# Mamba layer of a hybrid kernel: which engine fills the states of which passes, two additions moved to VectorE, and the steps of a unit in a new order

## The chip, the cores and the metric

The kernel runs on one core of a Trainium2 chip. The metric is the device time of one execution in microseconds, as the median of three runs. A core has five engines, each with an instruction stream of its own, that meet only at semaphores: TensorE (PE in the profile; its weight loads are PEld), VectorE (DVE), ScalarE (ACT), GpSimd (POOL) and SyncE (SP), which only issues transfers here.

## The reference

The input is 32 sequences of 256 tokens of 128 channels. Four layers follow each other, each with a layer norm ahead of it and a residual addition behind it: a linear attention, a gated feed-forward layer, a Mamba layer and the feed-forward layer again. The change is in the Mamba layer alone:

```python
xc, z = split(x @ W_in)                       # 2 x 256 channels, in two halves of 128
xc = silu(causal_conv(xc, 4 taps) + conv_b)
B = (xc @ W_xproj)[..., 16:]                  # 16 values per token
delta = softplus(xc @ W_dt + b_dt)
s_t = exp(delta * A) * s_(t-1) + delta * xc * B_t      # 256 channels x 16 states
y_t = sum over the states of s_t * B_t, plus Dp * xc
out = (y * silu(z)) @ W_out
```

All data is fp32.

## The kernel before

`x_res` holds all of x in SBUF (the on-chip memory with 128 partitions). The Mamba layer takes it in 16 **units** of two sequences (512 tokens, u). A unit has two halves h of 128 channels with 16 states each; a **pass** k (0 to 15) handles two states of a half (g = 0, 1), so passes 0 to 7 are half 0 and passes 8 to 15 half 1. All engines run the same written-out loop over u and k, each with its own steps, and wait on counters. A pass goes through these steps:

- `exps` (ScalarE): decay = exp(delta * A), one activation for each g, into one of `ND = 3` PSUM slots. The activation of scan n waits until scan n - 3 is done, and ScalarE runs it one pass ahead.
- `drive` (VectorE or GpSimd): states = dx * B for both g, 1024 elements. VectorE reads dx from a PSUM copy (`ps_dx`, filled by `copy_dx`, one half at a time), GpSimd from SBUF. VectorE drives two passes ahead of its scan.
- `scan` (VectorE): two scans of 512 elements, in place in `states`, decay from PSUM.
- for a **plain** pass (2, 3, 6, 7, 10, 11, 14, 15; `READS`): `read` (GpSimd) multiplies the states by B, and `total` (TensorE) adds them to `ps_y` with eight matmuls, two passes behind.
- for an **interleaved** pass (0, 1, 4, 5, 8, 9, 12, 13): two passes share a **quad** (`LIFTED`) whose four rows are interleaved, so an element of a row lies 16 bytes from the next. Here a quad takes four turns t: `lift` (TensorE) transposes 512 elements into the one bank `ps_st`, `copy_lift` (ScalarE) copies them to one of two SBUF buffers, and `multiply` (TensorE) adds their product with B to `ps_y`.

`states` has eight slots, so `drive` of pass k waits until pass k - 8 has been summed or lifted (`await_slot`). Beside the passes, the steps that prepare unit u + 1 or u + 2 and finish unit u - 1 stand at fixed k in each engine's loop: `vector_stats`, `gpsimd_rstd`, `scalar_normalise`, `transpose`, `copy_xt` (layer norm), `z_matrix`, `copy_z`, `conv`, `silu` (two function-table loads around three activations), `b_matrix`, `take_b`, `spread_b` (SyncE: B goes to DRAM and comes back broadcast), `mask_b`, `dt_matrix`, `softplus_dt`, `sum_delta`, `copy_delta`, `take_dx`, `copy_dx`, and `take_y`, `skip_term`, `turn_y`, `copy_y`, `project_out`, `copy_out`. The matmul results of these steps share two banks, `bank_a` and `bank_b`. Two sums are made on TensorE: `sum_delta` adds ln(1 + exp(-|.|)) to the bank by an identity matmul and `copy_delta` copies it out; `project_out` adds x by an identity matmul and `copy_out` copies the result to `x_res`.

Before, VectorE drives the interleaved passes and GpSimd the plain ones (`POOL_DRIVES`, and `POOL_PLAN`, which says at which k GpSimd drives which pass). The four turns of a quad take two passes: at k0 + 2 and k0 + 3 TensorE lifts two each, and ScalarE copies two in each of those passes.

## Time and profile before

| | |
|---|---|
| median of 3 runs | 1422.81 us (1422.48 to 1423.54) |
| the profiled execution, its own time | 1417.86 us |
| span of its trace, first to last instruction | 1416.1 us |
| busy share of the span | PE 79%, PEld 53%, DVE 85%, ACT 67%, POOL 72% |
| mean granted TensorE clock | 0.932 |

All times in rows are microseconds unless marked ns. "Busy" is time in which an engine executes; what stands in brackets or behind the second bar is idle time of that engine ahead of the instructions, and the instruction that ended it ("<-"). `L974` is line 974 of the kernel. The trace follows one execution, which took 4.95 us less than the median of the runs.

### The profile page before, as it was taken

How to read it: one execution, taken by the hardware profiler on the slowest of the kernel's cores; microseconds unless marked ns; L12 is line 12 of the kernel's file. 1: busy time of each engine (PE TensorE's matmuls, PEld its weight loads, DVE VectorE, ACT ScalarE, POOL GpSimd, SP SyncE). 2: the span in 40 equal slices, each digit the busy share in tenths (PEclk: the TensorE clock that was granted, in tenths of full speed). 3: DMA queues.
4: the chain of work that ended last, by engine and by line, in shares of the span. 5: the costliest groups of instructions: out<-in, count | busy, mean ns of one | idle time of the engine just before them, and what ended most of it. 6: DMA issues, size and time to landing. Idle time of an engine off the chain costs nothing. (4 is left out here: it accounts for less than half of the span.)

```text
span 1416.1 us, 22493 instructions
## 1 busy us (share of the span) xinstructions
PE 1120.6 (79%) x7360; PEld 751.3 (53%) x7360; DVE 1205.2 (85%) x1628; ACT 949.6 (67%) x1701; POOL 1012.8 (72%) x771
## 2 busy tenths in 40 slices
PE   5998999597777877778787788878778787776778
PEld 3776766474444545545454454546455454544556
DVE  4999999884588989888888988889898898989788
ACT  3444444484676776877677686867868687685486
POOL 5878878692566767676775867776686677767686
PEclk9999999798889999999999998999999998997989
DMA  4000000000330320303023030311303032130002
GB/s 166 2 0 0 0 0 0 1 2 0 134 136 1 134 114 22 135 1 135 31 105 135 1 135 0 136 63 73 135 1 135 1 135 94 43 135 1 1 23 97
DMA packets 20994, 87.35 MB, mean 62 GB/s; under 512 B 4896, under 2 KB 5664, under 8 KB 12576
## 3 DMA queue, kind: packets, MB, share of 16 engines
q1 hardware_dynamic: 20896, 86.10, 15.4%
q8 instruction: 55, 0.90, 0.3%
q14 instruction: 43, 0.35, 0.1%
HBM read 81.37 MB, written 4.72 MB: 61 GB/s over the span
## 5 line engine op out<-in xcount | busy, mean ns | idle before, releaser
L974 DVE TENSOR_TENSOR_SCAN mamba_states<-mamba_decay,mamba_states 128x512 f32<-128x512 f32 x512 | 587.3, 1209 | 71.6 <-ACT mamba_decay L1284 71.5
L923 POOL TENSOR_TENSOR mamba_states<-mamba_states,mamba_b_all 128x1024 f32<-128x1024 f32 x128 | 305.0, 2383 | 274.2 <-DVE mamba_states L974 257.6
L1284 ACT ACTIVATE mamba_decay<-mamba_delta,mamba_a_neg 128x510 f32<-128x510 f32 x512 | 345.6, 688 | 158.2 <-DVE mamba_states L974 157.8
L962 DVE TENSOR_TENSOR mamba_states<-mamba_ps_dx,mamba_b_all 128x1024 f32<-128x1024 f32 x128 | 260.5, 2036 | 58.4 <-ACT mamba_ps_dx L1265 58.4
L917 POOL TENSOR_TENSOR mamba_states<-mamba_dx,mamba_b_all 128x1024 f32<-128x1024 f32 x128 | 304.0, 2375 | 0.1
L1082 PE MATMUL mamba_ps_st<-ident,mamba_states 128*128 128x128 f32 x1024 | 169.0, 290 | 134.3 <-ACT mamba_lifted_st L1276 121.5
L1082 PEld LDWEIGHTS mamba_ps_st<-ident,mamba_states 128*128 128x128 f32 x1024 | 114.9, 146 | 195.0 <-DVE mamba_states L974 101.2
L1276 ACT COPY mamba_lifted_st<-mamba_ps_st 128x512 f32<-128x512 f32 x256 | 149.1, 582 | 73.9 <-PE mamba_ps_st L1082 73.5
L1007 PE MATMUL mamba_ps_y<-ident,mamba_states 128*128 128x128 f32 x1024 | 157.5, 308 | 4.4 <-POOL mamba_states L923 4.3
L625 PE MATMUL att_ps_sum<-att_kv,att_triangle 128*128 128x288 f32 x512 | 142.0, 410 | 18.1 <-POOL att_kv L495 17.3
L1007 PEld LDWEIGHTS mamba_ps_y<-ident,mamba_states 128*128 128x128 f32 x1024 | 136.6, 161 | 35.3 <-issue 25.5
L495 POOL TENSOR_TENSOR att_kv<-att_qk,att_v_one 128x1152 f32<-128x1152 f32 x64 | 137.8, 2174 | 8.9 <-DVE att_qk L538 7.6
L1007 PE MATMUL mamba_ps_y<-mamba_lifted_st,mamba_b_diag 128*32 128x128 f32 x2048 | 105.7, 293 | 22.4 <-ACT mamba_lifted_st L1276 22.4
L625 PEld LDWEIGHTS att_ps_sum<-att_kv,att_triangle 128*128 128x128 f32 x512 | 91.3, 190 | 49.5 <-POOL att_kv L495 21.7
L1007 PEld LDWEIGHTS mamba_ps_y<-mamba_lifted_st,mamba_b_diag 128*32 128x32 f32 x2048 | 42.8, 110 | 111.5 <-issue 68.2
L556 DVE TENSOR_REDUCE att_num_den<-att_prod 128x144 f32<-128x1152 f32 x64 | 91.0, 1423 | 12.3 <-ACT att_prod L719 11.2
L547 DVE TENSOR_TENSOR att_prod<-att_ps_sum,att_qk 128x576 f32<-128x576 f32 x128 | 94.4, 737 | 5.2 <-PE att_ps_sum L625 5.1
L377 ACT ACTIVATE ffn_xn<-x_res,ffn_shift,ffn_rstd 128x128 f32<-128x128 f32 x128 | 52.7, 484 | 17.6 <-POOL ffn_shift L247 17.6
L1004 PE MATMUL mamba_bank_b<-mamba_xt,conv_w 128*128 128x512 f32 x128 | 59.9, 592 | 0.0
L158 ACT ACTIVATE att_xn<-x_res,att_shift,att_rstd 128x128 f32 (+1 forms) x64 | 26.3, 482 | 49.9 <-POOL att_shift L149 49.9
L1004 PE MATMUL mamba_ps_t<-mamba_xt,conv_w 128*128 128x512 f32 x128 | 58.1, 596 | 0.0
L901 POOL TENSOR_TENSOR mamba_dx<-mamba_delta,mamba_xc 128x1024 f32<-128x1024 f32 x16 | 38.2, 2386 | 23.4 <-ACT mamba_delta L1256 23.4
(141 smaller groups left out, 1881.8 us busy)
## 6 DMA issues: line engine op xcount, KB each, us to landing
mamba_b_all<-b_rows SPq DMA_DIRECT2D x64, 1024.0 KB, 8.1
mamba_b_diag<-b_rows SPq DMA_DIRECT2D x128, 64.0 KB, 8.3
out_x<-x_res SPq DMA_DIRECT2D x16, 256.0 KB, 2.0
x_res<-in_x SPq DMA_DIRECT2D x1, 3584.0 KB, 13.7
x_res<-in_x SPq DMA_DIRECT2D x1, 512.0 KB, 3.8
conv_w<-in_conv_w SPq DMA_DIRECT2D x1, 512.0 KB, 4.0
b_rows<-mamba_b_t SPq DMA_DIRECT2D x16, 32.0 KB, 1.6
w_in<-in_W_in SPq DMA_DIRECT2D x1, 256.0 KB, 9.2
```

Of the source, the lines that this page charges most:

```text
L495: nc.gpsimd.tensor_tensor(kv[:, s, t], k.broadcast_to([P, H, HE, HD]), v.broadcast_to([P, H, HE, HD]), ALU.mult).then_inc(kv_ready, 1)
L547: nc.vector.tensor_tensor(out, sums, q.unsqueeze(3).broadcast_to([P, NBK, HB, HE, HD]), ALU.mult).then_inc(prod_ready, 1)
L625: op = nc.tensor.matmul(ps_sum[:, n % 2, b, 0:BC], triangle[:], kv[:, s, t, h:h + HB].rearrange("p h e d -> p (h e d)"), start=True, stop= ...
L917: nc.gpsimd.tensor_tensor(pair(k), dx[:, u % 2, h, :].unsqueeze(1).broadcast_to([P, GS, UC]), b_all[:, u % 2, GS * j:GS * (j + 1), :], ALU ...
L923: nc.gpsimd.tensor_tensor(states[:, k % NSC], states[:, k % NSC], b_all[:, u % 2, GS * j:GS * (j + 1), :], ALU.mult).then_inc(read_out, 1)
L962: nc.vector.tensor_tensor(pair(k), ps_dx[:].unsqueeze(1).broadcast_to([P, GS, UC]), b_all[:, u % 2, GS * j:GS * (j + 1), :], ALU.mult).the ...
L974: nc.vector.tensor_tensor_scan(flat, decay[:, n % ND].rearrange("p s t -> p (s t)"), flat, 0.0, ALU.mult, ALU.add).then_inc(scanned, 1)
L1004: return nc.tensor.matmul(out, lhsT, rhs, start=start, stop=stop)
L1007: return nc.tensor.matmul(out, lhsT, rhs, start=start, stop=stop, is_transpose=turned, skip_group_check=True)
L1082: op = nc.tensor.transpose(ps_st[:, b * P:(b + 1) * P], quad(k)[:, c0:c0 + P], consts["ident"][:])
L1276: nc.scalar.copy(lifted_st[:, s % 2, :], ps_st[:]).then_inc(lift_copied, 1)
L1284: nc.scalar.activation(decay[:, n % ND, :, 1:SEQ], seqs(delta[:, u % 2, h, :])[:, :, 1:SEQ], ACT.Exp, scale=a_neg[:, h, GS * j + g:GS * j ...
```

## The change

The roles are swapped: GpSimd drives the interleaved passes, in pairs two or three passes ahead, and VectorE drives the plain ones. `sum_delta` and `copy_delta` become one addition on VectorE (`take_delta`), the identity matmul of `project_out` and `copy_out` become another (`add_out`). A quad's four turns take four passes: one lift, one copy and one multiplication in each. The other steps get new places in the loops. The core of the diff:

```diff
-    POOL_DRIVES = (2, 3, 6, 7, 10, 11, 14, 15)
-    POOL_PLAN = {0: (3,), 3: (6,), 4: (7,), 7: (10,), 8: (11,), 11: (14,), 13: (15,), 15: (NI + 2,)}
+    POOL_DRIVES = (0, 1, 4, 5, 8, 9, 12, 13)
+    POOL_PLAN = {2: (4, 5), 6: (8, 9), 10: (12, 13), 14: (NI, NI + 1)}
...
             take_dx(0)
-            drive(0, 2)
+            drive(0, 0)
+            drive(0, 1)
...
                         mask_b(u)
-                    if k == 5 and u + 2 < NU:
+                    if k == 4 and u + 2 < NU:
                         front.gpsimd_rstd(pool, u + 2)
-                    if k == 12 and u + 1 < NU:
+                    if k == 10 and u + 1 < NU:
                         take_dx(u + 1)
                     if k in READS:
                         read(u, k)
...
+            def take_delta(u, h):
+                bank = (bank_b, bank_a)[h]
+                dve.wait_ge(dt_ln, DI * u + h + 1)
+                nc.vector.tensor_tensor(delta[:, u % 2, h, :], bank[:], dt_ln1p[:, h, :],
+                                        ALU.add).then_inc(delta_ready, 1)
...
             def take_y(u, h):
 
                 dve.wait_ge(summed, reads_to(u, h * NJ + NJ - 1))
+                dve.wait_ge(multiplied, TU * (NQ * u + NQ // DI * (h + 1)))
                 dve.wait_ge(gate_ready, u + 1)
                 after(dve, y_turned, DI * u + h)
                 nc.vector.tensor_tensor(y_gated[:], ps_y[:], z_gate[:, u % NZ, h, :], ALU.mult).then_inc(y_taken, 1)
...
+            def add_out(u):
+                dve.wait_ge(out_ready, u + 1)
+                nc.vector.tensor_tensor(x_res[:, u, :], bank_b[:], x_res[:, u, :], ALU.add).then_inc(x_ready, 1)
+
+            take_delta(0, 0)
+            take_delta(0, 1)
...
                 for k in range(NI):
-                    if k == 2 and u > 0:
+                    if k == 4 and u > 0:
                         take_y(u - 1, 1)
-                    if k == 10:
+                    if k == 12:
                         take_y(u, 0)
                     if k + 2 in DVE_DRIVES:
                         drive(u, k + 2)
-                    if k + 2 - NI in DVE_DRIVES and u + 1 < NU:
+                    if k + 2 - NI in DVE_DRIVES and nxt:
                         drive(u + 1, k + 2 - NI)
                     scan(u, k)
-                    if k == 0 and u + 2 < NU:
+                    if k == 3 and u + 2 < NU:
                         front.vector_stats(dve, u + 2)
+                    if k == 6 and nxt:
+                        take_delta(u + 1, 0)
+                    if k == 8 and nxt:
+                        take_delta(u + 1, 1)
+                    if k == 10 and u > 0:
+                        add_out(u - 1)
             take_y(NU - 1, 1)
+            add_out(NU - 1)
...
@@ -1043,18 +1063,11 @@
                 bank, sem = ((bank_b, dt0_ready), (bank_a, dt1_ready))[h]
                 if h == 0:
                     pe.wait_ge(xc_ready, u + 1)
-                    after(pe, y_copied, DI * (u - 1))
...
-            def sum_delta(u, h):
-
-                bank = (bank_b, bank_a)[h]
-                pe.wait_ge(dt_ln, DI * u + h + 1)
-                add(bank[:], consts["ident"][:], dt_ln1p[:, h, :], stop=True).then_inc(delta_summed, 1)
...
                 pe.wait_ge(y_taken, DI * u + h + 1)
                 if h == 0:
                     after(pe, x_ready, u)
-                else:
-                    pe.wait_ge(xc_ready, min(u + 3, NU))
+                elif u + 2 < NU:
+                    pe.wait_ge(delta_ready, DI * (u + 2) + 1)
...
             def project_out(u):
                 pe.wait_ge(y_copied, DI * (u + 1))
-                pe.wait_ge(delta_ready, min(DI * (u + 2) + 1, DI * NU))
-                add(bank_b[:], consts["ident"][:], x_res[:, u, :], start=True)
                 for j in range(TU):
                     for h in range(DI):
-                        op = add(bank_b[:, j * P:(j + 1) * P], y_t[:, h, j * P:(j + 1) * P], w_out[:, h, :],
-                                 stop=h == DI - 1)
+                        op = mm(bank_b[:, j * P:(j + 1) * P], y_t[:, h, j * P:(j + 1) * P], w_out[:, h, :],
+                                h == 0, h == DI - 1)
                 op.then_inc(out_ready, 1)
...
                 for k in range(NI):
-                    if k % NJ == 2:
+                    if k % NJ == 4:
                         skip_term(u, k // NJ)
...
                     for q, k0 in enumerate(LIFTED):
-                        if k == k0 + 2:
-                            lift(u, q, 0)
-                            lift(u, q, 1)
-                        if k == k0 + 3:
-                            multiply(u, q, 0)
-                            lift(u, q, 2)
-                            multiply(u, q, 1)
-                            lift(u, q, 3)
-                        if k == (k0 + 4) % NI and (u > 0 or k0 + 4 < NI):
-                            multiply(u - (k0 + 4) // NI, q, 2)
-                            multiply(u - (k0 + 4) // NI, q, 3)
-                    if k == 8 and nxt:
-                        sum_delta(u + 1, 0)
-                    if k == 10 and nxt:
-                        sum_delta(u + 1, 1)
+                        v, t = divmod(u * NI + k - k0 - 4, NI)
+                        if v >= 0 and t < TU:
+                            multiply(v, q, t)
                     v, j = (u, k - LAG) if k >= LAG else (u - 1, k + NI - LAG)
                     if v >= 0 and j in READS:
                         total(v, j)
                     if k == 0 and nxt:
                         conv(u + 1, 1, (2, 3))
-                    if k == 4 and u > 0:
+                    if k == 4 and nxt:
+                        b_matrix(u + 1)
+                    if k == 4 and nxt:
+                        dt_matrix(u + 1, 0)
+                    if k == 6 and nxt:
+                        dt_matrix(u + 1, 1)
+                    if k == 7 and u > 0:
                         turn_y(u - 1, 1)
-                    if k == 5 and nxt:
-                        b_matrix(u + 1)
-                    if k == 6 and nxt:
-                        dt_matrix(u + 1, 0)
-                    if k == 7 and nxt:
-                        dt_matrix(u + 1, 1)
                     if k == 9 and u > 0:
                         project_out(u - 1)
-                    if k == 11 and nxt2:
+                    if k == 10 and nxt2:
                         transpose(u + 2)
-                    if k == 12:
-                        turn_y(u, 0)
                     if k == 12 and nxt2:
                         z_matrix(u + 2, 0)
-                    if k == 13 and nxt2:
+                    if k == 13:
+                        turn_y(u, 0)
+                    if k == 14 and nxt2:
                         z_matrix(u + 2, 1)
                     if k == 14 and nxt2:
                         conv(u + 2, 0)
                     if k == 15 and nxt2:
                         conv(u + 2, 1, (0, 1))
-
-            multiply(NU - 1, NQ - 1, 2)
-            multiply(NU - 1, NQ - 1, 3)
+                    for q, k0 in enumerate(LIFTED):
+                        v, t = divmod(u * NI + k - k0 - 2, NI)
+                        if v >= 0 and t < TU:
+                            lift(v, q, t)
+
             for k in range(NI - LAG, NI):
                 total(NU - 1, k)
+            for k in range(NI - LIFTED[-1], NI - LIFTED[-1] + TU):
+                if 0 <= k - 4 < TU:
+                    multiply(NU - 1, NQ - 1, k - 4)
+                if 0 <= k - 2 < TU:
+                    lift(NU - 1, NQ - 1, k - 2)
             turn_y(NU - 1, 1)
             project_out(NU - 1)
...
                 act.wait_ge(ready, u + 1)
-                after(act, delta_summed, DI * (u - 1) + h + 1)
+                after(act, delta_ready, DI * (u - 1) + h + 1)
...
-            def copy_delta(u, h):
-
-                bank = (bank_b, bank_a)[h]
-                act.wait_ge(delta_summed, DI * u + h + 1)
-                nc.scalar.copy(delta[:, u % 2, h, :], bank[:]).then_inc(delta_ready, 1)
-
-            def copy_out(u):
-                act.wait_ge(out_ready, u + 1)
-                nc.scalar.copy(x_res[:, u, :], bank_b[:]).then_inc(x_ready, 1)
...
                         for q, k0 in enumerate(LIFTED):
-                            if k == k0 + 2:
-                                copy_lift(u, q, g)
-                            if k == k0 + 3:
-                                copy_lift(u, q, GS + g)
-                    if k == 3 and nxt:
+                            v, t = divmod(u * NI + k - k0 - 3, NI)
+                            if g == 0 and v >= 0 and t < TU:
+                                copy_lift(v, q, t)
+                    if k == 2 and nxt:
                         silu(u + 1)
-                    if k == 4 and u > 0:
+                    if k == 4 and nxt:
+                        take_b(u + 1)
+                    if k == 5 and nxt:
+                        softplus_dt(u + 1, 0)
+                    if k == 6:
+                        copy_dx(u, 1)
+                    if k == 7 and nxt:
+                        softplus_dt(u + 1, 1)
+                    if k == 8 and u > 0:
                         copy_y(u - 1, 1)
-                    if k == 5:
-                        copy_dx(u, 1)
-                    if k == 6 and nxt:
-                        take_b(u + 1)
-                    if k == 7 and nxt:
-                        softplus_dt(u + 1, 0)
-                    if k == 8 and nxt:
...
-                        copy_delta(u + 1, 0)
-                    if k == 9 and nxt:
-                        softplus_dt(u + 1, 1)
                     if k == 9 and nxt2:
                         front.scalar_normalise(act, u + 2)
-                    if k == 10 and nxt:
-                        copy_delta(u + 1, 1)
-                    if k == 10 and u > 0:
-                        copy_out(u - 1)
-                    if k == 12 and nxt2:
+                    if k == 11 and nxt2:
                         copy_xt(u + 2)
-                    if k == 12:
-                        copy_y(u, 0)
                     if k == 13 and nxt2:
                         copy_z(u + 2, 0)
-                    if k == 14 and nxt2:
+                    if k == 13:
+                        copy_y(u, 0)
+                    if k == 14 and nxt:
+                        copy_dx(u + 1, 0)
+                    if k == 15 and nxt2:
                         copy_z(u + 2, 1)
-                    if k == 13 and nxt:
-                        copy_dx(u + 1, 0)
+            for t in range(max(0, NI - LIFTED[-1] - 3), TU):
+                copy_lift(NU - 1, NQ - 1, t)
             copy_y(NU - 1, 1)
-            copy_out(NU - 1)
```

## Rows read from the trace of the kernel before

**Rows 1.** VectorE's timeline, one unit: start us, us, instruction, count [idle before <-releaser].
```profile
800.42 0.82 DVE L127 BATCH_NORM_STATS2 mamba_stats<-x_res 128x6 f32<-128x128 f32 x4
...
803.96 0.67 DVE L982 TENSOR_TENSOR mamba_y_gated<-mamba_ps_y,mamba_z_gate 128x512 f32<-128x512 f32 x1
...
804.54 2.03 DVE L962 TENSOR_TENSOR mamba_states<-mamba_ps_dx,mamba_b_all 128x1024 f32<-128x1024 f32 x1
...
806.41 2.31 DVE L974 TENSOR_TENSOR_SCAN mamba_states<-mamba_decay,mamba_states 128x512 f32<-128x512 f32 x2
...
860.83 0.84 DVE L127 BATCH_NORM_STATS2 mamba_stats<-x_res 128x6 f32<-128x128 f32 x4
```

**Rows 2.** Groups by line, VectorE: count | busy us, mean ns | idle before.
```profile
L974 DVE TENSOR_TENSOR_SCAN mamba_states<-mamba_decay,mamba_states 128x512 f32<-128x512 f32 x512 | 587.3, 1209 | 71.6 <-ACT mamba_decay L1284 71.5
...
L962 DVE TENSOR_TENSOR mamba_states<-mamba_ps_dx,mamba_b_all 128x1024 f32<-128x1024 f32 x128 | 260.5, 2036 | 58.4 <-ACT mamba_ps_dx L1265 58.4
...
L556 DVE TENSOR_REDUCE att_num_den<-att_prod 128x144 f32<-128x1296 f32 x32 | 48.1, 1503 | 12.3 <-ACT att_prod L719 11.2
...
L556 DVE TENSOR_REDUCE att_num_den<-att_prod 128x144 f32<-128x1152 f32 x32 | 42.9, 1342 | 0.0
...
L982 DVE TENSOR_TENSOR mamba_y_gated<-mamba_ps_y,mamba_z_gate 128x512 f32<-128x512 f32 x32 | 21.8, 680 | 18.7 <-PE mamba_ps_y L1007 18.7
```

**Rows 3.** Line of the scans: ns min/median/max, first and last start.
```profile
L974 DVE TENSOR_TENSOR_SCAN mamba_states<-mamba_decay,mamba_states x512: 1178/1200/1284, 369.7 to 1335.1; 128x512 f32<-128x512 f32 x171
```

**Rows 4.** VectorE's timeline, unit from 860.8 us: where it sat idle.
```profile
878.82 2.34 DVE L974 TENSOR_TENSOR_SCAN mamba_states<-mamba_decay,mamba_states 128x512 f32<-128x512 f32 x2 [3.53 <-ACT mamba_decay L1284]
...
893.12 2.34 DVE L974 TENSOR_TENSOR_SCAN mamba_states<-mamba_decay,mamba_states 128x512 f32<-128x512 f32 x2 [1.06 <-ACT mamba_decay L1284]
...
897.08 0.69 DVE L982 TENSOR_TENSOR mamba_y_gated<-mamba_ps_y,mamba_z_gate 128x512 f32<-128x512 f32 x1 [1.61 <-PE mamba_ps_y L1007]
```

**Rows 5.** ScalarE's timeline: a copy and the silu step; then one softplus.
```profile
812.37 0.58 ACT L1276 COPY mamba_lifted_st<-mamba_ps_st 128x512 f32<-128x512 f32 x1
...
812.96 1.28 ACT L1220 ACT_TABLE_LOAD   x1
...
817.78 1.30 ACT L1284 ACTIVATE mamba_decay<-mamba_delta,mamba_a_neg 128x510 f32<-128x510 f32 x2
...
829.62 0.69 ACT L1245 ACTIVATE mamba_dt_ln1p<-mamba_bank_b,b_dt 128x512 f32<-128x512 f32 x1
...
832.11 1.28 ACT L1284 ACTIVATE mamba_decay<-mamba_delta,mamba_a_neg 128x510 f32<-128x510 f32 x2
```

**Rows 6.** Groups by line, GpSimd.
```profile
L923 POOL TENSOR_TENSOR mamba_states<-mamba_states,mamba_b_all 128x1024 f32<-128x1024 f32 x128 | 305.0, 2383 | 274.2 <-DVE mamba_states L974 257.6 <-DMA mamba_b_all<-b_rows 16.6
...
L917 POOL TENSOR_TENSOR mamba_states<-mamba_dx,mamba_b_all 128x1024 f32<-128x1024 f32 x128 | 304.0, 2375 | 0.1
...
L908 POOL TENSOR_TENSOR mamba_b_diag<-mamba_b_diag,mamba_same_t 128x512 f32<-128x512 f32 x32 | 40.3, 1288 | 0.0
...
L146 POOL TENSOR_TENSOR mamba_rstd<-mamba_var_eps,neg_half 128x4 f32<-128x4 f32 x16 | 16.1, 1008 | 3.6 <-ACT mamba_xn L158 1.5
```

**Rows 7.** TensorE's timeline of matmuls, end of a unit.
```profile
849.23 1.06 PE L1004 MATMUL mamba_bank_b<-w_in,mamba_xt 128*128 128x128 f32 x8
...
850.12 0.60 PE L1082 MATMUL mamba_ps_st<-ident,mamba_states 128*128 128x128 f32 x4
...
852.10 3.60 PE L1004 MATMUL mamba_ps_t<-mamba_xt,conv_w 128*128 128x512 f32 x8
```

**Rows 8.** Busy us of each engine in two stretches; then granted clock, DMA.
```profile
815.00:820.00 5.00, 4.33 (x14) 2.71 (x15) 1.48 (x3) 4.97 (x7) 4.66 (x6) 0.50 0.00 0
...
850.00:855.00 5.00, 4.09 (x18) 2.30 (x17) 4.61 (x4) 3.00 (x6) 2.14 (x2) 1.00 0.00 0
```

**Rows 9.** Two waits: engine line <- releaser: us in total, times, longest.
```profile
PE mamba_ps_st L1082 <- ACT mamba_lifted_st L1276: 121.5, 157, 2.7
...
DVE mamba_states L962 <- ACT mamba_ps_dx L1265: 58.4, 32, 27.7
```

More of the change, by code:

```diff
@@ L832, in mamba_layer @@
         (xt_ready, z0_ready, z1_ready, z0_copied, z1_copied, c0_ready, c1_ready, xc_ready, gate_ready,
-         bm_ready, dt0_ready, dt1_ready, dt_abs, dt_relu, dt_exp, dt_ln, delta_summed, delta_ready, dx_ready,
+         bm_ready, dt0_ready, dt1_ready, dt_abs, dt_relu, dt_exp, dt_ln, delta_ready, dx_ready,
          dx_copied, y_taken, y_turned, y_copied, out_ready, x_ready) = (m.sem(n) for n in (
@@ L836, in mamba_layer @@
              "gate_ready", "bm_ready", "dt0_ready", "dt1_ready", "dt_abs", "dt_relu", "dt_exp", "dt_ln",
-             "delta_summed", "delta_ready", "dx_ready", "dx_copied", "y_taken", "y_turned", "y_copied", "out_ready",
+             "delta_ready", "dx_ready", "dx_copied", "y_taken", "y_turned", "y_copied", "out_ready",
              "x_ready"))
@@ L982, in take_y @@
                 nc.vector.tensor_tensor(y_gated[:], ps_y[:], z_gate[:, u % NZ, h, :], ALU.mult).then_inc(y_taken, 1)
-            drive(0, 0)
-            drive(0, 1)
+            def add_out(u):
[3 more added lines that the diff above has]
+            take_delta(0, 1)
             for u in range(NU):
+                nxt = u + 1 < NU
                 for k in range(NI):
-                    if k == 2 and u > 0:
+                    if k == 4 and u > 0:
                         take_y(u - 1, 1)
-                    if k == 10:
+                    if k == 12:
                         take_y(u, 0)
@@ L1128, in _ @@
             dt_matrix(0, 1)
-            sum_delta(0, 0)
-            sum_delta(0, 1)
             transpose(1)
```

2 lines of the change are left out of this document (removed).

## The prediction

> **What bounds the kernel now.** I read the table first: VectorE is the busiest engine, and no engine is full. Then the span of the layer that the change touches: the scans start at 369.7 and end at 1336.3 (1335.1 + 1.2) [rows 3], 966.6 us for 16 units, 60.4 us each; the layer-norm statistics of one unit start 60.4 us after those of the one before [rows 1]. Then VectorE's timeline and groups, for what fills a unit and what stands between. An instruction starts a little before the recorded end of the one ahead of it, so I use the distance of the starts: 1.12 us for a scan (2.24 for two), 1.87 for a drive, 0.58 for `take_y`, 1.29 for the statistics [rows 1]. A unit is then 32 x 1.12 + 8 x 1.87 + 2 x 0.58 + 1.29 = 53.2 us of VectorE. The groups give its idle time: 71.6 ahead of scans, 58.4 ahead of drives, of which 27.7 is the start of the layer [rows 9], and 18.7 ahead of `take_y` [rows 2]: 121 us, 7.6 per unit. Work and idle time make up the 60.4 within 0.4. So VectorE's order of work, with its stalls, sets the time, and I look for who ends the stalls [rows 4]: 3.53 us while ScalarE does `silu`, 1.06 around a softplus, 1.61 for the sum of a half, and a copy of dx twice a unit. GpSimd is no bound: 8 reads and 8 drives at 2.35 from start to start, 2.5 for the masks, 2.35 for dx (1024 elements too) and some 1.7 for the norm (1.0 of it the power) are 44 us [rows 6].
>
> **VectorE's drives.** A drive takes 2.04 us recorded for 1024 elements, `take_y` 0.68 for 512 with the same kinds of operands (one from PSUM, one from SBUF) [rows 2]. What differs is the interleaved output, and the twofold read of dx. The two reductions give the price of an element at full rate: 144 more take 0.161 us, 1.12 ns each [rows 2]. So a plain drive is 0.68 + 512 x 1.12 ns = 1.25 recorded, 1.11 from start to start: 8 x 0.76 = 6.1 us less per unit. The other bound is that nothing changes (1.87), if it is the broadcast read that costs. I take 1.11, as only the output differs from the nearest row.
>
> **The additions.** `take_delta` twice and `add_out` once have the form of `take_y`: 3 x 0.58 = 1.7 us more. VectorE's unit: 53.2 - 6.1 + 1.7 = 48.9 us. Off TensorE go four identity matmuls of the two sums and two of x; off ScalarE three copies of 0.58, some 1.7 us per unit.
>
> **GpSimd's drives.** No row has GpSimd writing interleaved. Low end: 2.35, as now; nothing is read in another way, so I see no gain. High end: VectorE's ratio, 1.87 / 1.11, gives 4.0. I take 2.35: the scans write (and read) interleaved rows at 1.12 us for 512 elements, 2.2 ns each, and cost the same plain or interleaved (minimum to maximum is 1178 to 1284 ns over all 512) [rows 3], and VectorE's own interleaved drive needs 1.8 ns per element; GpSimd's pace is 2.3 ns [rows 6], slower than either write.
>
> The Trainium skill (SBUF — State Buffer, section "Door 1: The DMA port swizzle") says that SBUF lines are 16 bytes and an access that crosses to a new line each time pays a penalty; for VectorE's drives the trace bears it out (2.04 us against the 1.25 worked out). Taken for GpSimd too, it would bring 4.0 us and rival 1. "GPSIMD Engine Reference" of the Trainium skill, section "Performance pitfalls for Q7 kernels", prices a read with a step over 8 bytes at half as much again, by which a drive would be an estimated 3.5 us; no row here shows it, and it speaks of reads.
>
> **The order, stall by stall.** Now each wait behind VectorE's 48.9 us. ScalarE holds three decays at most, so any ScalarE gap longer than VectorE's work in hand stalls it. I follow one unit boundary in rows: a decay 0.65, a copy 0.55, `silu` 4.8 (812.96 to 817.78), a softplus 2.5 [rows 5]; a lift 0.65, `z_matrix` 0.9, `conv` of a half 3.5 (8 matmuls of 512 columns), of two taps half of it, 1.8, as `b_matrix` and a `dt_matrix`, and `total`, eight small matmuls as `z_matrix`, 0.95 [rows 7]. Zero is the end of pass 12.
>
> - ScalarE copies z (3.5) and y (4.05) behind decay 14. `z_matrix(u+2, 1)` must wait for that copy: TensorE does it till 5.05, `conv` till 8.5, and only then the lift of quad 3, turn 0: 9.15. ScalarE, in order, sits in `copy_lift` from 7.1 till then; decay (0, 1) of the next unit is ready at 10.4, wanted at 10.07. Lost 0.4.
> - The two-tap `conv` now waits for `copy_z` at the end of ScalarE's pass 15 (10.95): 12.75, lift 13.4, copy 14.0, decay (1, 1) 14.65, wanted at 13.8. Lost 0.9. Then `total`, two more taps and the lift: 16.75, decay (2, 1) 18.0, wanted at 16.95. Lost 1.1.
> - Turns 2 and 3 copied, decay (3, 1) 19.85, `silu` till 24.65, decay (4, 0) 25.4. VectorE has two scans, the statistics, `take_y` and a drive to cover it, till 24.4. Lost 1.0, where 3.5 were lost before.
> - Quad 0's first turn is copied only behind that (25.95), and TensorE needs it before `total(2)` (27.2), `b_matrix` (29.0), `dt_matrix` (30.7) and the lift of turn 2 (31.35): decay (6, 1) is 0.35 late, and the softplus ends at 35.1 while `take_delta` on VectorE wanted it at 33.8. Lost 1.7.
> - The second softplus ends 0.5 late for its `take_delta`; small ones make 0.4.
>
> Sum 6.0 us per unit: 48.9 + 6.0 = 54.9, say 55.0. What goes: the waits for dx (its copy is two passes ahead of the drive), for the half's sum (`take_y` two passes later), and TensorE's 121.5 us of waiting for a copy between two lifts [rows 9], which cost VectorE nothing by itself. Queues that steps are moved past: GpSimd drives quads behind the last lift of the slot (2.8, 18.5 and 32.6 on the same clock, each 7 us or more before the scan), so its waits reach nobody; `mask_b` and `take_dx` keep 2 passes of room. The transfers of B are asked for two passes earlier by ScalarE's loop, and their buffers are free by then.
>
> **The sum.** 16 x (60.4 - 55.0) = 86 us less. At the end of the layer the last quad's turns 2 and 3 now stand behind the last `total`, each a lift 0.65 and a copy 0.6: 3 us more. The profiled execution took 1417.86, span 1416.1: 1417.9 - 86 + 3 = 1335. The median of the runs was 4.95 above that execution; I add it: 1340.
>
> **The rivals.** Each is a place where the account could be wrong.
> 1. *Interleaved writes cost GpSimd 4.0 us.* Its unit is 8 x 4.0 + 8 x 2.35 + 6.6 = 57.4 and it becomes the bound: 1423 - 16 x 3.0 = 1375. For: VectorE pays for the same write. Against: the paces above. Break-even is near 4.4. Chance 12%. The rule on lines of "SBUF — State Buffer" (the Trainium skill) would bring this about.
> 2. *The stalls go.* TensorE and ScalarE catch up faster than my clock says (without the fixed part of a wait at each step); VectorE at 48.9 with 1.5 of stalls is 50.4: 1423 + 3 - 160 = 1266. For: VectorE is busy without a gap where its helpers are ahead. Against: ScalarE's own unit, in order: 32 decays 20, 16 lift copies 9, `silu` 4.8, two softplus 5, norm and other copies 6, together 45 of the 50.4. Chance 15%.
> 3. *Slower: TensorE does the boundary at 1.2 GHz.* The granted clock was 0.50 at 815 to 820 us, while `silu` held TensorE's inputs back, and 1.00 at 850 to 855, over the convolutions [rows 8]. From `z_matrix` to the last lift of the boundary are 0.9 + 3.5 + 0.65 + 1.8 + 0.65 + 0.95 + 1.8 = 10.25 us of matmuls, in ScalarE's way through `copy_lift`. All at half clock it is 10.25 more: 65 us per unit, 1423 + 3 + 16 x 4.8 = 1503. It decides from 5.4 us per unit, about half of that stretch. Against: the stretch is dense, as now. Chance 10%.
> 4. *The plain drive still takes 1.87.* VectorE's unit is 55.0, and stalls of 6.0 that its longer work half covers leave 58 to 59.5: 1388 to 1412. Against: `take_y`. Chance 7%.
> The forecast has the other 56%; its own range, from one of its stalls missed or made twice (2 us per unit), is 1308 to 1372.
>
> **Range and chances.** From rival 2 to rival 1 and somewhat above, for a unit's stalls of 9: 1266 to 1392; rivals 3 and 4 are left out. A change of 0.2% is 2.8 us, about what a measurement of this kernel can tell from none. Faster: the forecast, rivals 1 and 2 and the fast end of 4, less some room for what I have not seen: 0.85. Slower: rival 3 and a dearer write than 4.4: 0.11. Same 0.04.
>
> **What the profile after will show.** Right: plain drives at 1.2 to 1.3 us, GpSimd's drives at 2.3 to 2.4, units of 55 us between two statistics, VectorE's idle time mostly behind decays of passes 0 to 2, 4 and 6 and before `take_delta`, ScalarE waiting in `copy_lift` for TensorE at the boundary. Wrong: drives of GpSimd above 3 us and VectorE waiting for them (rival 1); hardly an idle gap and a unit near 50 (rival 2); convolutions of 1.2 us a matmul (rival 3); drives of 2 us on VectorE (rival 4).

## Result, and the profile after

The changed kernel takes 1470.53 us (median of 4 runs, 1470.27 to 1473.02), the kernel before 1422.70 beside it (4 runs, 1422.48 to 1423.54): 1.0339 times as long, 95% interval 1.0321 to 1.0357. Slower by 48 us, where 83 us less were forecast.

First the line of the scans, the counterpart of [rows 3] (ns min/median/max, first and last start), then VectorE's groups, the counterpart of [rows 2].
```profile
L981 DVE TENSOR_TENSOR_SCAN mamba_states<-mamba_decay,mamba_states x512: 1187/1212/1236, 368.5 to 1385.5; 128x512 f32<-128x512 f32 x171
```
```profile
L981 DVE TENSOR_TENSOR_SCAN mamba_states<-mamba_decay,mamba_states 128x512 f32<-128x512 f32 x512 | 598.6, 1209 | 198.3 <-ACT mamba_decay L1278 197.7 <-POOL mamba_states L917 0.6
L969 DVE TENSOR_TENSOR mamba_states<-mamba_ps_dx,mamba_b_all 128x1024 f32<-128x1024 f32 x128 | 154.2, 1204 | 3.1 <-ACT mamba_ps_dx L1259 3.1
...
L990 DVE TENSOR_TENSOR mamba_y_gated<-mamba_ps_y,mamba_z_gate 128x512 f32<-128x512 f32 x32 | 21.2, 663 | 7.1 <-issue 7.1
...
L961 DVE TENSOR_TENSOR mamba_delta<-mamba_bank_b,mamba_dt_ln1p 128x512 f32<-128x512 f32 x16 | 11.1, 692 | 39.7 <-ACT mamba_dt_ln1p L1254 39.7
```
The scans last from 368.5 to 1386.7, 63.6 us per unit; it was 60.4 [rows 3] and 55.0 was forecast. VectorE's work did shrink: a drive went from 2036 to 1204 ns. But it now stands idle 198.3 us ahead of scans, where it was 71.6 [rows 2]. The work saved, and more, has become waiting for a decay.

GpSimd's groups (counterpart of [rows 6]), then the largest waits of the kernel (engine line <- releaser: us, times, longest). The one of `mamba_ps_st` for `mamba_lifted_st` answers to [rows 9], where it was 121.5.
```profile
L917 POOL TENSOR_TENSOR mamba_states<-mamba_dx,mamba_b_all 128x1024 f32<-128x1024 f32 x128 | 301.9, 2383 | 319.4 <-PE mamba_ps_st L1095 319.3
L923 POOL TENSOR_TENSOR mamba_states<-mamba_states,mamba_b_all 128x1024 f32<-128x1024 f32 x128 | 300.9, 2374 | 3.7 <-DVE mamba_states L981 3.7
```
```profile
POOL mamba_states L917 <- PE mamba_ps_st L1095: 319.3, 62, 8.4
ACT mamba_lifted_st L1270 <- PE mamba_ps_st L1095: 242.9, 97, 7.0
DVE mamba_states L981 <- ACT mamba_decay L1278: 197.7, 125, 4.4
...
PE mamba_ps_st L1095 <- ACT mamba_lifted_st L1270: 142.6, 86, 5.7
...
PE mamba_ps_y L1027 <- POOL mamba_states L923: 99.8, 35, 4.9
...
ACT mamba_b_t L1242 <- PE mamba_ps_t L1024: 60.0, 15, 4.8
```
GpSimd's spare time has changed places. Before, it waited in `read`, for scans, and its drives waited 0.1 us in all [rows 6]; now it waits in its drives, for a `lift` of TensorE, 62 times, about 5 us each, and the reads behind them start late. The other rows fit that lateness: TensorE's `total` waits for a read (99.8; it was 4.3 before), ScalarE's `copy_lift` for a lift (242.9), VectorE's scan for the decay behind that copy (197.7). The wait of `copy_lift` in the kernel before:
```profile
ACT mamba_lifted_st L1276 <- PE mamba_ps_st L1082: 73.5, 102, 4.7
```

One turn of this in the timeline after, all engines (start us, us, instruction, count, [idle before <-releaser]):
```profile
857.92 2.37 PEld L1024 LDWEIGHTS mamba_bank_b<-w_out,mamba_y_t 128*128 128x128 f32 x16
...
860.32 0.60 PE L1095 MATMUL mamba_ps_st<-ident,mamba_states 128*128 128x128 f32 x4
...
861.09 4.72 POOL L917 TENSOR_TENSOR mamba_states<-mamba_dx,mamba_b_all 128x1024 f32<-128x1024 f32 x2 [5.96 <-PE mamba_ps_st L1095]
...
865.76 2.37 POOL L901 TENSOR_TENSOR mamba_dx<-mamba_delta,mamba_xc 128x1024 f32<-128x1024 f32 x1
...
868.09 4.69 POOL L923 TENSOR_TENSOR mamba_states<-mamba_states,mamba_b_all 128x1024 f32<-128x1024 f32 x2
...
870.53 1.97 PE L1027 MATMUL mamba_ps_y<-ident,mamba_states 128*128 128x128 f32 x8 [4.92 <-POOL mamba_states L923]
...
872.29 1.91 PE L1024 MATMUL mamba_ps_t<-w_in,mamba_xt 128*128 128x128 f32 x8
...
873.99 1.06 PE L1095 MATMUL mamba_ps_st<-ident,mamba_states 128*128 128x128 f32 x4
...
875.09 0.59 ACT L1270 COPY mamba_lifted_st<-mamba_ps_st 128x512 f32<-128x512 f32 x1 [6.95 <-PE mamba_ps_st L1095]
...
876.30 1.22 DVE L981 TENSOR_TENSOR_SCAN mamba_states<-mamba_decay,mamba_states 128x512 f32<-128x512 f32 x1 [4.42 <-ACT mamba_decay L1278]
...
877.91 4.72 POOL L917 TENSOR_TENSOR mamba_states<-mamba_dx,mamba_b_all 128x1024 f32<-128x1024 f32 x2 [5.13 <-PE mamba_ps_st L1095]
```
Read it from the top. GpSimd stands at pass 10, ahead of the drives of passes 12 and 13. These write the slots of quad 1, so they wait for its last lift, which the new order puts at the end of TensorE's pass 9, behind `project_out` (857.92). That lift comes at 860.32. The two drives (4.7) and dx (2.4) then run, though nobody wants them yet, and the read of pass 10, whose scan is long done, comes only behind them: 868.09 to 870.5. TensorE has reached `total` of that read and waits 4.92; then follow `total`, `z_matrix` and only then the next lift, at 873.99. ScalarE has sat 6.95 in `copy_lift` with the next decay behind it, and VectorE starves for 4.42. The last lift of the next quad is late as well, and lets GpSimd's next drives go at 877.91. It is a ring: lift, drives, read, `total`, lift.

A unit has four such turns, and the ring doesn't close with a wait at each. Two lines of TensorE, one turn earlier and one later:
```profile
852.85 1.09 PE L1027 MATMUL mamba_ps_y<-ident,mamba_states 128*128 128x128 f32 x8 [0.92 <-POOL mamba_states L923]
...
884.85 1.99 PE L1024 MATMUL mamba_bank_b<-mamba_xt,conv_w 128*128 128x512 f32 x4 [1.43 <-ACT mamba_z_gate L1220]
```
At 852.85 `total` waits only 0.92 for its read. The next two pairs of drives start at 892.80 and 910.59, behind lifts that no waiting `total` held: ahead of the first stands the boundary, with a convolution that waits for `copy_z` (884.85), ahead of the second `silu` and what TensorE does behind it. Over the whole kernel `total` waits for a read 35 times, for 64 quads. So the ring adds its delay at some quads, and other steps in front of the lifts theirs at the rest.

The granted clock in a stretch of this wait and in the one after it (columns as in [rows 8]):
```profile
870.00:875.00 5.00, 4.47 (x23) 4.15 (x23) 1.89 (x2) 0.00 (x0) 2.78 (x2) 0.50 0.00 0
875.00:885.00 10.00, 8.57 (x62) 5.39 (x62) 6.49 (x6) 7.00 (x13) 7.09 (x4) 0.95 0.01 2
```
Behind its 4.92 us of standing still TensorE worked at the lower level, 1.2 GHz (granted 0.50): this `total` took 1.97 where the same step took 1.09 at other places, `z_matrix` 1.91 where it was 1.06 [rows 7], the lift 1.06 for 0.60. So the wait is paid for a second time on the same path, some 2.2 us here.

### The profile page after: what moved, and what is told of

Its sections match the earlier page's. It is cut to its first block and busy times, and to the rows that moved or that the text cites. A ratio compares the mean times of both kernels' runs of the same rounds, so it can differ in the third digit from the quotient of the medians.

```text
span 1471.3 us, 22300 instructions
## 1 busy us (share of the span) xinstructions
PE 1121.4 (76%) x7264; PEld 782.3 (53%) x7264; DVE 1150.8 (78%) x1676; ACT 913.7 (62%) x1653; POOL 1011.9 (69%) x771
## 5 line engine op out<-in xcount | busy, mean ns | idle before, releaser
L981 DVE TENSOR_TENSOR_SCAN mamba_states<-mamba_decay,mamba_states 128x512 f32<-128x512 f32 x512 | 598.6, 1209 | 198.3 <-ACT mamba_decay L1278 197.7
L917 POOL TENSOR_TENSOR mamba_states<-mamba_dx,mamba_b_all 128x1024 f32<-128x1024 f32 x128 | 301.9, 2383 | 319.4 <-PE mamba_ps_st L1095 319.3
L923 POOL TENSOR_TENSOR mamba_states<-mamba_states,mamba_b_all 128x1024 f32<-128x1024 f32 x128 | 300.9, 2374 | 3.7 <-DVE mamba_states L981 3.7
L1270 ACT COPY mamba_lifted_st<-mamba_ps_st 128x512 f32<-128x512 f32 x256 | 149.6, 585 | 244.4 <-PE mamba_ps_st L1095 242.9
L1095 PE MATMUL mamba_ps_st<-ident,mamba_states 128*128 128x128 f32 x1024 | 175.4, 299 | 149.1 <-ACT mamba_lifted_st L1270 142.6
L1027 PE MATMUL mamba_ps_y<-ident,mamba_states 128*128 128x128 f32 x1024 | 176.1, 327 | 99.8 <-POOL mamba_states L923 99.8
L1095 PEld LDWEIGHTS mamba_ps_st<-ident,mamba_states 128*128 128x128 f32 x1024 | 129.7, 153 | 212.3 <-issue 180.6
L1027 PEld LDWEIGHTS mamba_ps_y<-ident,mamba_states 128*128 128x128 f32 x1024 | 139.6, 168 | 135.6 <-POOL mamba_states L923 109.3
L969 DVE TENSOR_TENSOR mamba_states<-mamba_ps_dx,mamba_b_all 128x1024 f32<-128x1024 f32 x128 | 154.2, 1204 | 3.1 <-ACT mamba_ps_dx L1259 3.1
L1027 PE MATMUL mamba_ps_y<-mamba_lifted_st,mamba_b_diag 128*32 128x128 f32 x2048 | 119.6, 309 | 0.3 <-ACT mamba_lifted_st L1270 0.3
L1024 PE MATMUL mamba_ps_t<-mamba_xt,conv_w 128*128 128x512 f32 x128 | 58.4, 598 | 0.0
```

Of the source, the lines that this page charges most:

```text
L917: nc.gpsimd.tensor_tensor(pair(k), dx[:, u % 2, h, :].unsqueeze(1).broadcast_to([P, GS, UC]), b_all[:, u % 2, GS * j:GS * (j + 1), :], ALU ...
L923: nc.gpsimd.tensor_tensor(states[:, k % NSC], states[:, k % NSC], b_all[:, u % 2, GS * j:GS * (j + 1), :], ALU.mult).then_inc(read_out, 1)
L969: nc.vector.tensor_tensor(pair(k), ps_dx[:].unsqueeze(1).broadcast_to([P, GS, UC]), b_all[:, u % 2, GS * j:GS * (j + 1), :], ALU.mult).the ...
L981: nc.vector.tensor_tensor_scan(flat, decay[:, n % ND].rearrange("p s t -> p (s t)"), flat, 0.0, ALU.mult, ALU.add).then_inc(scanned, 1)
L1024: return nc.tensor.matmul(out, lhsT, rhs, start=start, stop=stop)
L1027: return nc.tensor.matmul(out, lhsT, rhs, start=start, stop=stop, is_transpose=turned, skip_group_check=True)
```

## The experiments

Each ran beside the kernel before; times are medians, and ratios are to that kernel, with 95% intervals. Differences to the changed kernel are taken between medians of different sessions, over which the median of the kernel before stayed between 1418.4 and 1422.7. "A unit" is the time of the scans divided by 16. The chain described above is the "ring" of the expectations.

**The lifts at the top of a pass.** Only TensorE's list changes: the four `lift` lines move ahead of `total` (shortened here).
```
+                    for q, k0 in enumerate(LIFTED): ... lift(v, q, t)
                     v, j = (u, k - LAG) if k >= LAG else (u - 1, k + NI - LAG)
                     if v >= 0 and j in READS: total(v, j)
                     ...
-                    for q, k0 in enumerate(LIFTED): ... lift(v, q, t)
```


> The changed kernel with one move: in each pass TensorE's lift stands ahead of total instead of at the end of the pass. Ring theory (last lift of a quad, then two drives and two reads on GpSimd, then total, then the last lift of the next quad, which stands behind that total on TensorE; copy_lift and the decays hang on the lifts): the ring is cut, since a lift no longer waits for a read; unit from 63.6 us to 56 to 58, time 1335 to 1385. Rival 'spread copies' (one copy between every two decays is late by ScalarE's own load, whoever is ahead of the lift): within 10 us of the changed kernel's 1470. Rival 'boundary' (the convolutions and z_matrix ahead of the lift at passes 12 to 15, and the half clock): lifts leave those too at this pass's place, but the four-matmul steps of the pass before still stand ahead; 1430 to 1460.


Measured: 1371.02 us, 0.9652 (0.9628 to 0.9676), a unit 57.3. The same work in another order is 99 us faster than the changed kernel: inside the ring's range, and outside those of both rivals. Its waits:
```profile
DVE mamba_states L981 <- ACT mamba_decay L1278: 101.4, 59, 4.5
...
ACT mamba_lifted_st L1270 <- PE mamba_ps_st L1095: 75.4, 48, 5.2
```
ScalarE's wait in `copy_lift` falls from 242.9 to 75.4 and VectorE's for decays from 197.7 to 101.4.

**Each read directly behind one drive.** GpSimd's list alone: one drive ahead of each read, not two ahead of both.
```
-    POOL_PLAN = {2: (4, 5), 6: (8, 9), 10: (12, 13), 14: (NI, NI + 1)}
+    POOL_PLAN = {2: (4,), 3: (5,), 6: (8,), 7: (9,), 10: (12,), 11: (13,), 14: (NI,), 15: (NI + 1,)}
```


> The changed kernel, GpSimd's drives one in each of two passes: drive, read, drive, read instead of drive, drive, read, read. Ring theory: the ring has the same four instructions between the last lift of one quad and of the next, and only the first total comes 2.35 us earlier; 1450 to 1475. Theory 'the reads are late because both drives stand ahead of the first': the first total is earlier at each quad and most of its wait on TensorE goes; 1400 to 1440.


Measured: 1420.86, 1.0008 (0.9993 to 1.0023), a unit 60.5: 50 us off, all that the change had lost. `total`'s wait for reads fell from 99.8 to 22.8. My own number for the ring (1450 to 1475) was too high here; that two drives stand ahead of the first read is worth what the other reading said.

**The read at half its size.** The read multiplies only the first of a pass's two states; the product with B for the second is left out, so the read has 512 elements.
```
-   tensor_tensor(states[:, k % NSC], states[:, k % NSC], b_all[:, u % 2, GS * j:GS * (j + 1), :], ALU.mult)
+   tensor_tensor(states[:, k % NSC, 0], states[:, k % NSC, 0], b_all[:, u % 2, GS * j, :], ALU.mult)
```


> The changed kernel with GpSimd's reads over 512 instead of 1024 elements: the product with B is left out for the second state of each plain pass. Ring theory: two reads of the ring cost about 1.2 us less each, 2.4 per quad, 9.5 per unit, until another chain binds at about 55: 1335 to 1380. Rivals without GpSimd in the chain (spread copies, boundary): 1460 to 1472.


Measured: 1438.22, 1.0133 (1.0112 to 1.0154), 32 us less. The ring was to give 90 to 135, its rivals at most 10, so neither number held. `total`'s wait fell from 99.8 to 58.4 only, and GpSimd's wait for lifts rose to 422.3: a faster GpSimd comes to its drives sooner and stands there longer. That speaks for the lift as what holds the reads back, more than the reads' own length.

**The old two-pass turns.** All turns of a quad lifted and copied within two passes as in the kernel before, at the top of a pass; `take_y` and `skip_term` where they were (TensorE's lines, shortened; the copies move likewise).
```
-                        if v >= 0 and t < TU: lift(v, q, t)
+                        if k == k0 + 2: lift(u, q, 0); lift(u, q, 1)
+                        if k == k0 + 3: multiply(u, q, 0); lift(u, q, 2); multiply(u, q, 1); lift(u, q, 3)
```


> The changed kernel with a quad's four turns in two passes as before, lifts at the top of the pass, and take_y and skip_term at their old places; GpSimd's plain order, the roles and the additions stay changed. Ring theory: slots come free two passes earlier, GpSimd's drives do not wait, no lift stands behind a read: 1330 to 1390. If the spread is harmless and the new places of the other steps cost the time: 1440 to 1475.


Measured: 1486.42, 1.0479 (1.0447 to 1.0512), slower still, against my expectation. GpSimd's wait for lifts did fall, from 319.3 to 76.0, and the time did not:
```profile
ACT mamba_lifted_st L1271 <- PE mamba_ps_st L1095: 230.7, 209, 6.3
...
POOL mamba_states L917 <- PE mamba_ps_st L1095: 76.0, 44, 4.1
...
DVE mamba_y_gated L990 <- PE mamba_ps_y L1027: 56.7, 15, 5.4
```
ScalarE now waits in `copy_lift` 209 times, and VectorE waits 56.7 us in `take_y`, which stands two passes earlier, where the changed kernel has 7.1. So the total of the drives' wait does not tell what the order costs, and taking back the spread turns does not by itself bring the loss back. The run moves several steps at once; which of them makes it slower than the changed kernel I did not settle.

**Both orders together.** The first two edits in one kernel.


> The changed kernel with both moves: the lifts ahead of total, and GpSimd's drives one in each of two passes. If the two cut different links (total to lift; drives ahead of both reads), VectorE's waits for GpSimd are next: 1345 to 1371. If they cut the same link of one ring, the second move gives nothing more or makes the quads' drives late: 1366 to 1385.


Measured: 1364.42, 0.9620 (0.9602 to 0.9637). With the lifts at the top, the place of the reads is worth some 5 us instead of 50, which just meets the range written down for two different links. The two edits act largely on the same loss, as two places to cut one ring would.

**The parts of the change on the old order.** First the exchanged drives alone, in the kernel before, with its two-pass turns (reads between drives as above).
```
-    POOL_DRIVES = (2, 3, 6, 7, 10, 11, 14, 15)
+    POOL_DRIVES = (0, 1, 4, 5, 8, 9, 12, 13)
+    POOL_PLAN = {2: (4,), 3: (5,), 6: (8,), 7: (9,), 10: (12,), 11: (13,), 14: (NI,), 15: (NI + 1,)}
```


> The kernel before with the roles alone swapped: VectorE drives the plain passes, GpSimd the interleaved ones one in each of passes 2, 3, 6, 7, 10, 11, 14, 15; order, turns and additions as before. If VectorE's 0.83 us less per drive reaches the end, the unit is 60.4 - 6.6 = 53.8: 1312 to 1345. If the swap itself brings the ring (a quad's drive waits for its last lift and the read waits behind it), it stays within 20 us of before: 1400 to 1440.


Measured: 1368.87, 0.9649 (0.9631 to 0.9667). VectorE's groups:
```profile
L975 DVE TENSOR_TENSOR_SCAN mamba_states<-mamba_decay,mamba_states 128x512 f32<-128x512 f32 x512 | 592.4, 1207 | 152.7 <-ACT mamba_decay L1283 152.1 <-POOL mamba_states L917 0.6
L963 DVE TENSOR_TENSOR mamba_states<-mamba_ps_dx,mamba_b_all 128x1024 f32<-128x1024 f32 x128 | 153.4, 1198 | 27.4 <-ACT mamba_ps_dx L1264 27.4
```
The drives give VectorE back 107 us of busy time (260.5 less 153.4), 49.5 of them reach the end, and idle time ahead of scans goes from 71.6 to 152.7. The result lies between the two ranges written down: half of the gain arrives. I read the idle time as ScalarE's steps, which shorter drives cover less of; no run tests that alone.

Then the two additions alone, in the kernel before:


> The kernel before with the two additions alone moved to VectorE. VectorE 1.7 us more per unit, its stalls for ScalarE a little shorter (1.7 us of copies gone): 1405 to 1445. If ScalarE and TensorE were the bound in disguise it would be faster than 1400.


Measured: 1411.28, 0.9964 (0.9942 to 0.9986): 7 us less, although VectorE got more to do; within the range written down.

Both, with the old order:


> The kernel before with the roles swapped and the additions moved, old order and old turns: everything of the change but the order. If the order and the spread turns alone made the loss: 1315 to 1360, and 110 to 155 us below the changed kernel. If the roles or the additions made it: above 1420.


Measured: 1387.07, 0.9779 (0.9760 to 0.9797), between the two ranges again. On the exchanged drives the additions cost 18 us, for a reason that no run shows. The two parts that prices were worked out for make the kernel 31 us faster; the rest of the change, the new order with its spread turns and its pairs of drives, loses 83 from there. 50 of these 83 are what taking the pairs apart gave above.

**`total` a pass later.** The changed kernel, with `total` three passes behind the scan.
```
-            LAG = 2
+            LAG = 3
```


> The changed kernel with total three passes behind the scan instead of two; the lifts stay behind total and behind the convolutions. Ring theory: the read has a pass more (some 3.5 us) before TensorE asks for it, so the total ahead of a quad's last lift is the one of a pass whose read is long done; 1375 to 1420. Rival 'steps between' (lifts are late because z_matrix, conv, b_matrix and dt_matrix stand ahead of them in the pass): 1460 to 1475.


Measured: 1415.94, 0.9955 (0.9936 to 0.9973), 55 us faster than the changed kernel by one constant, inside the ring's range and far from the 1460 to 1475 of the rival. TensorE waits 47.1 for reads and not 99.8. The mean granted clock is 0.886, the same as in the changed kernel: the gain comes without any in the mean clock.

**The lifts directly behind `total`.** Between the two readings of the first experiment: is it `total` that holds the lift, or the convolutions and projections behind it?
```
                     if v >= 0 and j in READS: total(v, j)
+                    for q, k0 in enumerate(LIFTED): ... lift(v, q, t)
                     if k == 0 and nxt: conv(u + 1, 1, (2, 3))
```


> The changed kernel with the lift directly behind total, ahead of the convolutions, z_matrix, b_matrix and dt_matrix of the pass. Ring theory: the link from read to total to lift stays, so most of the loss stays: 1440 to 1470. Rival 'steps between': nearly all the gain of moving the lift to the top: 1370 to 1390.


Measured: 1416.60, 0.9966 (0.9952 to 0.9980). Half of the 99 us, and outside both ranges: moving past the front steps gives 54 us, moving past `total` as well another 45. Both hold the lift, and neither reading was right alone.

**Boundary steps one pass later**, on top of both orders: `take_b`, the softplus steps, `take_delta`, the second `turn_y` with its copy, and the projection with its addition.


> Lifts ahead of total, drives one in each of two passes, and ScalarE's take_b and softplus steps (with take_delta, turn_y, copy_y, project_out and add_out behind them) one pass later, since ScalarE waited 78 us for b_matrix in the kernel with the lifts moved. If that wait held the decays up: 1320 to 1355. If it only moves to the next step: 1355 to 1375.


Measured: 1366.78, 0.9616 (0.9591 to 0.9642): as without it. VectorE's idle time ahead of scans fell from 98.5 to 85.7, and the time stayed.

**`total` three passes behind, and the lifts directly behind it.**


> The changed kernel with total three passes behind the scan and the lift directly behind total, ahead of the front steps: each of the two alone took 54 us off. If they are two separate delays of the same lifts (the wait for a read, and the front steps), they add up until the chains of the kernel with the lifts at the top bind: 1360 to 1380. If both only shorten one and the same wait: 1400 to 1416.


Measured: **1321.19 us, 0.9296 (0.9270 to 0.9323)**: 100 us faster than the kernel before and 149 faster than the changed one. Two edits of 55 and 54 us give 149 together, more than their sum, which I had not expected; 1360 to 1380 was written down. The scans of this kernel, their group, and the same stretch of a unit as above:
```profile
L981 DVE TENSOR_TENSOR_SCAN mamba_states<-mamba_decay,mamba_states x512: 1193/1199/1236, 367.9 to 1235.6; 128x512 f32<-128x512 f32 x171
```
```profile
L981 DVE TENSOR_TENSOR_SCAN mamba_states<-mamba_decay,mamba_states 128x512 f32<-128x512 f32 x512 | 590.0, 1205 | 64.4 <-ACT mamba_decay L1278 63.8 <-POOL mamba_states L917 0.6
```
```profile
791.30 4.74 POOL L917 TENSOR_TENSOR mamba_states<-mamba_dx,mamba_b_all 128x1024 f32<-128x1024 f32 x2 [2.16 <-PE mamba_ps_st L1095]
...
795.98 2.37 POOL L901 TENSOR_TENSOR mamba_dx<-mamba_delta,mamba_xc 128x1024 f32<-128x1024 f32 x1
...
798.30 4.73 POOL L923 TENSOR_TENSOR mamba_states<-mamba_states,mamba_b_all 128x1024 f32<-128x1024 f32 x2
...
800.75 1.09 PE L1027 MATMUL mamba_ps_y<-ident,mamba_states 128*128 128x128 f32 x8 [0.55 <-POOL mamba_states L923]
800.83 0.58 ACT L1270 COPY mamba_lifted_st<-mamba_ps_st 128x512 f32<-128x512 f32 x1
801.20 6.78 DVE L981 TENSOR_TENSOR_SCAN mamba_states<-mamba_decay,mamba_states 128x512 f32<-128x512 f32 x6
```
Again two drives, dx, two reads: GpSimd is no quicker. But TensorE comes to `total` a pass later and waits 0.55 instead of 4.92, and the step takes 1.09 again; the copy does not wait, and VectorE runs six scans without a gap. Over the kernel `total` waits 12.9 us for reads. The mean granted clock is 0.952, where the changed kernel had 0.886. A unit is 54.3 us.

## Why the prediction was wrong

**Right: the prices of drives and additions.** The plain drive on VectorE took 1204 ns (1250 worked out), an addition 692 (the row of `take_y` said 680), GpSimd's interleaved drive 2383 (2375 taken). So rivals 1 and 4 are out. VectorE's load follows from the stretch of the scans in the changed kernel, and below it in the last experiment (columns as in [rows 8]; VectorE's busy time is the third):
```profile
368.50:1386.70 1018.20, 749.92 (x5372) 507.65 (x5372) 794.73 (x841) 678.24 (x1135) 690.54 (x357) 0.86 0.18 72
```
```profile
367.90:1236.80 868.90, 685.86 (x5380) 452.21 (x5379) 784.67 (x841) 676.08 (x1136) 691.27 (x357) 0.95 0.21 84
```
In the changed kernel that is 49.7 us of work per unit where 48.9 was forecast, and 14.0 idle where 6.0 was. The idle time also puts rival 2 out.

The line rule of "SBUF — State Buffer" (the Trainium skill, section "Door 1: The DMA port swizzle") says that an access that crosses to a new 16-byte line each time pays a penalty. VectorE's fall from 2036 to 1204 ns agrees with it, since only the step of the output differs; GpSimd's rows do not bear it out (2383 ns interleaved, 2374 for the plain read beside it). The half again of "GPSIMD Engine Reference" (the Trainium skill, section "Performance pitfalls for Q7 kernels"), which is stated for reads, would have made an estimated 3.5 us of this write, where the trace shows 2.38.

**Right: the silu stall.** It shrank from 3.53 [rows 4] to 1.08 at 834.62 in the unit listed below; 1.0 was worked out.

**The step that failed** is the last bullet's sentence on the queues: "GpSimd drives quads behind the last lift of the slot [...] so its waits reach nobody". I asked only whether the scan of the driven pass had room, and it had: VectorE waited 0.6 us in all for GpSimd's drives. I did not ask what stands behind the waiting drive on GpSimd: two reads, which TensorE's `total` wants two passes behind the scan. The reads left behind the drives, `total` and the lift behind `total` close the ring. Cutting it at the reads gives 50 us, at `total`'s lag 55, at the lift's place 54 to 99. With it go two sentences that lean on the same view. That GpSimd is no bound because a unit holds only 44 us of its work is true of its work (1012 us busy in 1471), and yet the order of its queue delays the others. And TensorE's wait for a copy between two lifts was listed under "What goes": it grew from 121.5 to 142.6.

**Also missed, and smaller:** the path behind `silu`. The forecast has 3.05 us from the end of quad 0's first copy (25.95 on its clock) to the end of `b_matrix` (29.0). In the trace it is 6.4, from 899.9 to 906.3, since a lift, `skip_term`, which the change puts at this pass, and a multiplication stand in between, the first two at the lower clock (granted 0.50 over 900 to 903):
```profile
900.02 1.09 PE L1095 MATMUL mamba_ps_st<-ident,mamba_states 128*128 128x128 f32 x4 [5.65 <-ACT mamba_lifted_st L1270]
...
900.90 1.92 PE L1027 MATMUL mamba_ps_y<-mamba_d_diag,mamba_xc 128*128 128x128 f32 x8
...
904.36 1.89 PE L1024 MATMUL mamba_ps_t<-mamba_xc,w_b 128*16 128x512 f32 x4
...
906.29 0.57 ACT L1242 COPY mamba_b_t<-mamba_ps_t 16x512 f32<-16x512 f32 x1 [3.96 <-PE mamba_ps_t L1024]
```
ScalarE's wait in `take_b` is 60.0 us over 15 units, 4.0 each, and the scan behind it starts 2.38 late (842.70 in the list below).

**Rival 3** had the right sign by another way. The convolution at the boundary ran at full pace (3.60 us at 879.03, as in [rows 7]); the slow matmuls stood behind GpSimd's reads and behind `silu`. One constant took away 55 us at the same mean clock of 0.886, so that gain came without a rise of the mean clock. The sign given for this rival, 1.2 us a matmul, does not follow from the rows either: twice the 3.60 / 8 of [rows 7] is 0.9.

**In numbers.** 16 x (63.6 - 55.0) = 138 us. This is the miss of the profiled execution, 1473 against the 1335 worked out for it; the median came 2.5 below that execution, where the forecast added 4.95, which leaves the miss of 130. Of the 138, 126 are idle time of VectorE and 12 are work. Its idle gaps over one unit, from one layer-norm statistics to the next, show where:
```profile
834.62 2.34 DVE L981 TENSOR_TENSOR_SCAN mamba_states<-mamba_decay,mamba_states 128x512 f32<-128x512 f32 x2 [1.08 <-ACT mamba_decay L1278]
...
842.70 1.22 DVE L981 TENSOR_TENSOR_SCAN mamba_states<-mamba_decay,mamba_states 128x512 f32<-128x512 f32 x1 [2.38 <-ACT mamba_decay L1278]
...
845.01 1.22 DVE L981 TENSOR_TENSOR_SCAN mamba_states<-mamba_decay,mamba_states 128x512 f32<-128x512 f32 x1 [1.08 <-ACT mamba_decay L1278]
...
847.51 0.69 DVE L961 TENSOR_TENSOR mamba_delta<-mamba_bank_b,mamba_dt_ln1p 128x512 f32<-128x512 f32 x1 [1.28 <-ACT mamba_dt_ln1p L1254]
...
876.30 1.22 DVE L981 TENSOR_TENSOR_SCAN mamba_states<-mamba_decay,mamba_states 128x512 f32<-128x512 f32 x1 [4.42 <-ACT mamba_decay L1278]
...
878.62 2.34 DVE L981 TENSOR_TENSOR_SCAN mamba_states<-mamba_decay,mamba_states 128x512 f32<-128x512 f32 x2 [1.09 <-ACT mamba_decay L1278]
...
884.32 1.23 DVE L981 TENSOR_TENSOR_SCAN mamba_states<-mamba_decay,mamba_states 128x512 f32<-128x512 f32 x1 [1.11 <-ACT mamba_decay L1278]
...
888.52 2.34 DVE L981 TENSOR_TENSOR_SCAN mamba_states<-mamba_decay,mamba_states 128x512 f32<-128x512 f32 x2 [0.73 <-ACT mamba_decay L1278]
...
892.06 3.45 DVE L981 TENSOR_TENSOR_SCAN mamba_states<-mamba_decay,mamba_states 128x512 f32<-128x512 f32 x3 [1.20 <-ACT mamba_decay L1278]
```
The boundary lost 3.0 here (the last three), where 2.4 was forecast; `silu` 1.1 for 1.0; the path behind it 4.7 (842.70 to 847.51) for 2.2; and the turn of the ring followed above 5.5 (876.30 and 878.62), where the forecast has 0.4 at most. The gaps make 14.7 with one of 0.29. So in this unit the turn of the ring is some three fifths of the 8.7 that were missed, and the path behind `silu` most of the rest.

The last experiment leaves the prices as they are and takes most of that wait away: 49.0 us of work and 5.3 of idle time, a unit of 54.3, near the 55.0 worked out without the ring. It also moves the lifts ahead of the boundary's steps, which the forecast did not have, so the nearness is in part luck. What stays open: how much of the loss is the lower clock behind the waits (TensorE is busy 686 us in this stretch at a mean of 0.95, and 750 us with the same matmuls in the changed kernel at 0.86), why the two edits together give more than their sum, and why the two-pass turns in the changed kernel are slower.

## What to carry to other kernels

When a step is moved in an in-order queue so that it waits, list what is queued behind it and follow each of those to its reader, until the list ends or comes back to the start; spare time on the engine did not warn of it here. A wait that closes a ring across engines can be cut at more than one link; here the cheapest cuts were a consumer one step later (one constant, 55 us) and the releasing step nearer the head of its queue (54 to 99). Shortening the busiest engine's work can uncover waits for its helpers: of 107 us saved on the drives alone, 49.5 arrived.

## What the runs showed of the hardware

GpSimd writes pairs of rows element by element interleaved at the price of a plain write, 2383 against 2374 ns for 1024 fp32 elements, while VectorE's drive with that output took 2036 ns and with a plain one 1204. A scan of VectorE costs 1.21 us for 512 elements, interleaved or plain (1187 to 1236 ns over all 512 scans of both kinds). So the exchange of the drives took 107 us off VectorE's busy time and added none to GpSimd's (304.0 before, 301.9 after).
